# A graph layer's segment sums with the one-hots' number row in a PSUM bank and one bank less for the sums

## The chip, the cores and the metric

One core of a Trainium2 chip runs the whole program as one launch. The metric is device time in microseconds of one execution. Three executions of the kernel before were timed; one more was profiled.

## The reference, cut to what matters

```
xn = layernorm(x)                                   # 3125 nodes, 256 features
proj_f = einsum('ni,rio->rno', xn, Wf)              # 16 relations, each way
m_f = (proj_f[etypes, src] + bias_f) * norm_f[:, None]
m_forward = segment_sum(m_f, dst, num_segments=n)   # 53125 edges
m_backward = the same with Wb, and src and dst exchanged
x = x + (2 * xn @ loop_weight + self_bias + m_forward + m_backward) + mixer(xn)
x = x + experts(layernorm(x))                       # 8 experts, top 2
```

The change touches the two segment sums alone: for each destination node, the rows of all its edges are added up, and the degree with them.

## The kernel before, in words

**The sums.** The edges are sorted on the chip by destination and laid out in 440 tiles of 128 edges each way (`TE`; 416 gathers of 128 rows, `EC`, fill them). Tile number n goes from 0 to 439 forward and from 440 to 879 backward. For each tile:

- GpSimd gathers 128 rows of 256 numbers from a projected table in HBM into a ring of 32 slots (`gather`, L755, an indirect DMA whose 128 row numbers stand in SBUF). Gather m reuses a slot and so waits for the sums that read it.
- VectorE makes a 128x128 one-hot matrix that says which of the 128 nodes of a bin each edge belongs to. `onehots` (L764) makes four at once: 512 comparisons a partition of a row of numbers 0 to 127 (`iota`, a slice of the constants `cst` in SBUF) with four columns of node numbers (`loc`, in `arena`, SBUF too). There is room for eight one-hots.
- TensorE multiplies one-hot and rows into a PSUM bank (`sum_tile`, L789). Of the first 416 forward tiles every second one is split: ScalarE copies the rows rounded (`high_half`, L826), VectorE subtracts to get the rest (`low_half`, L834), and two matmuls on rounded halves replace the one (L785, L786).
- VectorE adds the bank to the bin's accumulator in SBUF, 257 columns, at an address that it reads from a table (`add_sums`, L854). The one-hots of later tiles are issued inside this loop, after every fourth add.

**The banks.** PSUM has eight banks, `ps[0]` to `ps[7]`. `sum_bank(n)` deals the sums out: while the sort of the backward edges still holds banks 2 and 3 (n below `WIDE` = 283), they go round `NARROW`, three banks; after that round `SEG`, four. `user[n]` is the sum that had the bank last; before sum n starts, TensorE waits until that sum has been added (`s_ac`):

```
        NARROW, SEG = (1, 6, 7), (2, 3, 6, 7)
            if user[n] is not None:
                e.wait_ge(s_ac, user[n] + 1)
```

**What lies around.** Each engine has one queue in program order, written out by hand. From 424 us on, TensorE alternates a slot of the backward projection (`project`, L696, four 512-column passes) with two or three forward sums, and with a piece of the backward sort (L603) in every second or third slot. VectorE's part of a slot is, in this order: one or more steps of the sort's one-hots (`edge_onehots`, L520, L525, L529), the low halves of tiles that come next, the adds of this slot's sums. From about 1045 us the mixer takes the place of the projection (row tiles of keys and queries, then keys, attention, MLP), still with two to nine sums in each of its steps; the sums end at 1718 us. Then come the router and the experts (L2046, L2057), which the change does not touch.

Before the first one-hots VectorE clears `kmax` (L1281) and waits for the end of the forward projection (`s_pj`). Bank 7 holds totals of the sort until `edge_places(1)` has read them, just ahead of that. Its last use is by the transposes of the router, long after the last one-hot. In the mixer's first loop VectorE adds two sums, then the rest of the row tile's sums, then it adds the loop product (`loop_added`, L1306); after the last row tile it takes a maximum over what TensorE transposed (L1335).

Of the kernel before, what the change touches and what calls it, by code (L numbers as in the profile page):

```python
# [4 lines left out]
P = 128  # L5
NT = 25
# [98 lines left out]
def build(nc, a, out):  # L105
# [12 lines left out]
    with ctx:  # L118
# [15 lines left out]
        def sems(name, n, whole=False):  # L134
            return [sem(f"{name}{i}", whole) for i in range(n)]
# [16 lines left out]
        ps = [ctx.enter_context(nc.psum_tensor(f"bank{i}", [P, 512], f32)) for i in range(8)]  # L152
        ident, iota = cst[:, C_ID:C_ID + P], cst[:, C_IOTA:C_IOTA + P]
        tri, ones = cst[:, C_TRI:C_TRI + P], cst[:, C_ONE:C_ONE + P]
        pid = cst[:, C_TOK:C_TOK + 1]

        def ar(off, n, rows=P):
            return arena[0:rows, off:off + n]
# [30 lines left out]
        V = Engine(None, nc.vector, s_v)  # L189
# [5 lines left out]
        vec, act, pe = nc.vector, nc.scalar, nc.tensor  # L195
# [538 lines left out]
        lo = [half_t[:, HB * (C + 2) + j * C:HB * (C + 2) + (j + 1) * C] for j in range(HB)]  # L734
        msg_all = ar(R2, RING * W)
        acc = [ar(ACCF, NT * W), ar(R1, NT * W)]
        NARROW, SEG = (1, 6, 7), (2, 3, 6, 7)
        s_ga = sems("gather", GS)
        s_oh, s_sm, s_ac, s_ones, s_zf, s_zb, s_hi, s_lo, ldx_again = (sem(n) for n in
            ("onehots", "segment_mm", "accumulated", "ones_set", "zero_forward", "zero_backward", "high_halves",  # L740
# [17 lines left out]
        oh_all = onehot[:, :].rearrange("p (j c) -> p j c", c=P)  # L758
        four = [P, 4, P]

        def onehots(n):

            b, c = n % OHS, n % TE
            vec.tensor_tensor(oh_all[:, b:b + 4, :], iota.unsqueeze(1).broadcast_to(four),  # L764
                              loc[n // TE][:, c:c + 4].unsqueeze(2).broadcast_to(four),
                              ALU.is_equal).then_inc(s_oh, 1)

# [69 lines left out]
        def load_columns(n):  # L837

            t = n % TE
            _, at = nc.values_load_multi_w_load_instructions(  # L840
                gmapi[n // TE][0:1, t:t + 4], engines=(vec.engine,), min_val=0, max_val=(NT - 1) * W,
                skip_runtime_bounds_check_because="edge_places clamps the tile to NT - 1 before it multiplies by W")
            column.update((n + i, v) for i, v in enumerate(at))

        def add_sums(e, lo, hi):

            for n in range(lo, hi):
                d = n // TE
                if n == 0:
                    load_columns(0)  # L850
                e.wait_ge(s_sm, n + 1)
                V.wait(s_ac, n)
                to = acc[d][:, ds(column.pop(n), W)]
                vec.tensor_tensor(to, to, ps[sum_bank(n)][:, 0:W], ALU.add).then_inc(s_ac, 1)  # L854
                if n % 4 == 1 and n + 3 < 2 * TE:
                    load_columns(n + 3)
                if n % 4 == 3 and n + OHS - 3 < 2 * TE:
                    onehots(n + OHS - 3)
# [14 lines left out]
        def sum_bank(n):  # L873

            return NARROW[n % len(NARROW)] if n < WIDE else SEG[n % len(SEG)]
# [5 lines left out]
        M1E, KME, M2E, MCE, M3E, M4E = (TE + n for n in (111, 123, 162, 169, 215, 220))  # L881

        def rows_upto(t):
            return TE - LEFT + 8 * t if t <= 3 else TE + (M1E - TE) * (t - 3) // (NT - 3)
# [182 lines left out]
        with nc.Block() as block:  # L1067
# [172 lines left out]
            def _(e):  # L1240
# [38 lines left out]
                edge_slots(0)  # L1279
                edge_places(1)  # L1280
                V.mark(vec.memset(kmax[:, :], -3.0e38))  # L1281
                e.wait_ge(s_pj, SLOTS)
                for n in range(0, OHS, 4):
                    onehots(n)
# [15 lines left out]
                def loop_added(t):  # L1300

                    x1 = X1[:, ds(t * C, C)]
                    e.wait_ge(s_lp, t + 1)
                    if t == XT:
                        e.wait_ge(ldx_again, 16)
                    vec.scalar_tensor_tensor(x1, ps[1][:, 0:C], 2.0, x1, ALU.mult, ALU.add).then_inc(s_la, 1)  # L1306
# [10 lines left out]
                for t in range(NT):  # L1317
                    kv = kq[t % 3][:, 0:C]
                    qv = kq[t % 3][:, C:2 * C].rearrange("p (h s) -> p h s", s=HD)
                    e.wait_ge(s_kqc, t + 1)  # L1320
                    V.wait(s_kmx, t)
                    V.link(vec.tensor_reduce(rmax, qv, AX.X, ALU.max))
                    vec.tensor_tensor(kmax[:, :], kmax[:, :], kv, ALU.max).then_inc(s_kmx, 1)
                    vec.tensor_tensor(qv, qv, rmax.unsqueeze(2).broadcast_to([P, HEADS, HD]),
                                      ALU.subtract).then_inc(s_q, 1)
                    if t == 3:
                        e.wait_ge(s_zb, 1)
                    add_sums(e, rows_upto(t), rows_upto(t) + 2)
                    if t + 1 < NT:
                        if t > 0:  # L1330
                            q_rest(t - 1)
                        add_sums(e, rows_upto(t) + 2, rows_upto(t + 1))
                    loop_added(t)
                e.wait_ge(s_xp, K1)
                V.link(vec.tensor_reduce(kmT, ps[0][:, 0:C].rearrange("p (c n) -> p c n", c=2), AX.X, ALU.max))  # L1335
                for c in range(2):
                    ts(dg[c], ident, kmT[:, c:c + 1], ALU.mult).then_inc(s_xv, 1)
                add_sums(e, rows_upto(NT - 1) + 2, M1E + 3)
                q_rest(NT - 2)
                e.wait_ge(s_xp, K3)  # L1340
                V.link(vec.tensor_copy(kmb, ps[1][:, 0:C]))
# [768 lines left out]
```

## Time and profile before

| what | value |
|---|---|
| median of three runs | 2212.04 us (2211.57 to 2217.29) |
| profiled execution, its time | 2213.87 us |
| profiled execution, its span | 2212.10 us |
| TensorE matmuls busy | 1980.3 us, 90% of the span |
| VectorE busy | 1219.6 us, 55% |
| GpSimd busy | 994.1 us, 45% |
| ScalarE busy | 680.1 us, 31% |

PE is TensorE's matmuls, PEld its weight loads, DVE is VectorE, ACT ScalarE, POOL GpSimd. Shares are averages over stages with different limits; the stage that matters here runs from 424 to 1718 us. A row such as `A <- B` in a table of waits says that A stood idle and that B ended last before it went on; "remote" or "another core or an unknown queue" is a semaphore whose sender the profile did not find, and "issue" is a wait for nothing that it shows.

### The profile page before, as it was taken

How to read it: one execution, taken by the hardware profiler on the slowest of the kernel's cores; microseconds unless marked ns; L12 is line 12 of the kernel's file. 1: busy time of each engine (PE TensorE's matmuls, PEld its weight loads, DVE VectorE, ACT ScalarE, POOL GpSimd, SP SyncE). 2: the span in 40 equal slices, each digit the busy share in tenths (PEclk: the TensorE clock that was granted, in tenths of full speed). 3: DMA queues.
4: the chain of work that ended last, by engine and by line, in shares of the span. 5: the costliest groups of instructions: out<-in, count | busy, mean ns of one | idle time of the engine just before them, and what ended most of it. 6: DMA issues, size and time to landing. Idle time of an engine off the chain costs nothing.

```text
span 2212.1 us, 28547 instructions
## 1 busy us (share of the span) xinstructions
PE 1980.3 (90%) x8235; PEld 1345.8 (61%) x8235; DVE 1219.6 (55%) x2692; ACT 680.1 (31%) x1470; POOL 994.1 (45%) x967
## 2 busy tenths in 40 slices
PE   7999999889999998888788787899989669999998
PEld 3456544355555555444455455677778668888897
DVE  4999960177777775544676655645545841111111
ACT  2333333233333233323332121222222552222233
POOL 0000000356766766665556665666664113333332
PEclk9999999989999999999898899999999579999999
DMA  7432336445555555655544444333322374444473
GB/s 274 166 131 103 121 158 233 164 154 180 180 169 182 179 177 177 188 173 176 171 140 142 136 139 126 93 91 89 91 86 58 135 287 120 112 121 122 121 191 88
DMA packets 135876, 328.74 MB, mean 149 GB/s; under 512 B 24593, under 2 KB 66865, under 8 KB 134449
## 3 DMA queue, kind: packets, MB, share of 16 engines
q1 hardware_dynamic: 81744, 201.34, 25.0%
q0 software_dynamic: 50688, 123.79, 22.0%
q10 hardware_dynamic: 3296, 1.80, 0.3%
q8 instruction: 74, 1.21, 0.2%
q14 instruction: 74, 0.60, 0.1%
HBM read 198.13 MB, written 128.71 MB: 148 GB/s over the span
## 4 chain that ended last, share of the span: by engine, by line
PE 73%; DVE 9%; issue 6%; another core or an unknown queue 4%; ACT 3%; DMA 2%; DVEq 1%; POOL 1%; SPq 0%; ACTq 0%; POOLq 0%
PE bank L696 24%; PE bank L789 11%; PE bank L2046 9%; PE bank L2057 9%; PE bank L1966 4%; PE bank L1975 4%; DVE arena L854 3%; PE bank L603 2%; PE bank L785 1%; PE bank L786 1%; PE bank L1904 1%; PE bank L1943 1%; DVE arena L415 1%; POOL arena L755 1%
## 5 line engine op out<-in xcount | busy, mean ns | idle before, releaser
L696 PE MATMUL bank<-arena,work 128*128 128x512 f32 x1600 | 739.2, 598 | 12.4 <-issue 6.5
L854 DVE TENSOR_TENSOR arena<-arena,bank 128x257 f32 x880 | 370.0, 420 | 374.1 <-PE bank L789 161.3
L755 POOL DMA_INDIRECT arena<-table_bwd,arena x416 | 409.7, 985 | 243.6 <-PE bank L789 102.2
L755 POOL DMA_INDIRECT arena<-table_fwd,arena x416 | 422.2, 1015 | 201.8 <-issue 97.3
L696 PEld LDWEIGHTS bank<-arena,work 128*128 128x128 f32 x1600 | 292.9, 190 | 289.6 <-issue 272.1
L789 PE MATMUL bank<-arena,onehot 128*128 x1344 | 404.8, 400 | 44.5 <-issue 25.3
L689 ACT ACTIVATE arena<-bank 128x512 f32<-128x512 f32 x400 | 238.8, 597 | 541.5 <-PE bank L696 421.6
L789 PEld LDWEIGHTS bank<-arena,onehot 128*128 128x128 f32 x1344 | 241.9, 196 | 122.0 <-issue 95.4
L1790 ACT ACTIVATE arena<-bank,work 128x256 f32<-128x256 f32 (+1 forms) x280 | 120.6, 431 | 286.2 <-PE bank L2046 279.5
L764 DVE TENSOR_TENSOR onehot<-cst,arena 128x512 fp32r<-128x512 f32 x220 | 150.7, 685 | 97.9 <-PE bank L696 97.9
L2046 PE MATMUL bank<-xn,arena 128*128 128x256 f32 (+1 forms) x1120 | 202.2, 339 | 0.0
L1106 POOL DMA_INDIRECT out<-xn,work x56 | 89.5, 1598 | 249.7 <-DVE xn L199 182.8
L1582 DVE TENSOR_TENSOR xn<-bank,work 128x256 f32<-128x256 f32 x56 | 23.8, 425 | 321.5 <-PE bank L2057 321.5
L2057 PE MATMUL bank<-arena 128*128 x896 | 199.0, 379 | 0.0
L2046 PEld LDWEIGHTS bank<-xn,arena 128*128 128x128 f32 x1120 | 178.4, 192 | 16.7
L2057 PEld LDWEIGHTS bank<-arena 128*128 128x128 f32 x896 | 169.2, 190 | 22.4
L1072 POOL MEMSET arena<- 128x6425 f32 x1 | 5.5, 5454 | 316.0 <-DVE gmap_bwd L200 316.0
L785 PE MATMUL bank<-halves,onehot 128*128 128x258 f32 x208 | 99.7, 479 | 43.9 <-issue 24.7
L826 ACT ACTIVATE halves<-arena 128x256 fp32r x208 | 86.3, 415 | 143.4 <-DMA arena<-table_fwd,arena 96.8
L834 DVE TENSOR_TENSOR halves<-arena,halves 128x256 fp32r<-128x256 f32 x208 | 88.0, 424 | 64.3 <-issue 30.5
L1966 PE MATMUL bank<-arena 128*128 128x256 f32 (+1 forms) x416 | 105.2, 374 | 12.5 <-ACT arena L1741 7.5
L1975 PE MATMUL bank<-arena 128*128 128x256 f32 x400 | 106.0, 387 | 9.3 <-ACT arena L1741 8.2
(330 smaller groups left out, 1949.5 us busy)
## 6 DMA issues: line engine op xcount, KB each, us to landing
table_fwd<-arena SPq DMA_DIRECT2D x100, 512.0 KB
table_bwd<-arena SPq DMA_DIRECT2D x100, 512.0 KB
arena<-in_W SPq DMA_DIRECT2D x35, 1024.0 KB
arena<-in_W SPq DMA_DIRECT2D x2, 4096.0 KB, 14.1
arena<-table_fwd,arena POOLq DMA_INDIRECT x416
arena<-table_bwd,arena POOLq DMA_INDIRECT x416
work<-x_transposed SPq DMA_DIRECT2D x50, 128.0 KB
mix_rows<-arena SPq DMA_DIRECT2D x25, 256.0 KB
```

Source lines behind the costliest of these rows:

```text
L689: act.activation(ar(STG0 + s % 8 * 512, 512), ps[4 + s % 2][:, :], ACT.Copy).then_inc(s_po, 1)
L696: last = pe.matmul(ps[4 + s % 2][:, :], xT[t % 2][:, k * P:(k + 1) * P], ar(W_off[d] + k * 4096 + c * 512, 512), start=(k == 0), stop=(k = ...
L755: e.indirect_dma_start(msg[m % RING][:, 0:C], None, table[d], bass.IndirectOffsetOnAxis(ap=idx[d][:, j:j + 1], axis=0)).then_inc(s_ga[m % ...
L764: vec.tensor_tensor(oh_all[:, b:b + 4, :], iota.unsqueeze(1).broadcast_to(four), loc[n // TE][:, c:c + 4].unsqueeze(2).broadcast_to(four), ...
L785: pe.matmul(ps[sum_bank(n)][:, 0:C + 2], oh[n % OHS], hi[i % HB], start=True, stop=False)
L789: pe.matmul(ps[sum_bank(n)][:, 0:W], oh[n % OHS].bitcast(f32), msg_all[:, ds(place.pop(n), W)], start=True, stop=True).then_inc(s_sm, 1)
L854: vec.tensor_tensor(to, to, ps[sum_bank(n)][:, 0:W], ALU.add).then_inc(s_ac, 1)
L1790: act.activation(hT7[u % 2][:, j * C:j * C + n], ps[1 + j % 4][:, 0:n], ACT.Gelu, bias=aux[u % AR][:, 4 + j:5 + j]).then_inc(s_c7, 1)
L1966: last = pe.matmul(ps[4 + j % 2][:, 0:n], ar(W1T_off + k * HID + j * P, P), z2T[:, k * C:k * C + n], start=(k == 0), stop=(k == 1))
L1975: pe.matmul(bank, hT[:, j * C + u * P:j * C + (u + 1) * P], ar(W2T_off + j * C, C), start=(j == 0), stop=False)
L2046: last = pe.matmul(ps[1 + j % 4][:, 0:n], w1b[u % 4][:, k * HID + j * P:k * HID + (j + 1) * P], xT7[u % 2][:, k * C:k * C + n], start=(k = ...
L2057: last = pe.matmul(ps[5 + t % 2][:, 0:C], h, arena[:, ds(x * 2048 + (WE2 + j * C), C)], start=(j == 0), stop=(j == 7))
```

## The change

The row of numbers is copied once into columns 0 to 127 of bank 7, and the one-hots read it there. Bank 7 leaves both rounds: `NARROW` has two banks, `SEG` three. As three sums now fit ahead of the adds and not four, VectorE takes a third add ahead of the loop product in the last row tile of the mixer's first loop, and one less behind it.

```diff
+        iota_ps = ps[7][:, 0:P]
...
-        NARROW, SEG = (1, 6, 7), (2, 3, 6, 7)
+        NARROW, SEG = (1, 6), (2, 3, 6)
...
-            vec.tensor_tensor(oh_all[:, b:b + 4, :], iota.unsqueeze(1).broadcast_to(four),
+            vec.tensor_tensor(oh_all[:, b:b + 4, :], iota_ps.unsqueeze(1).broadcast_to(four),
...
                 V.mark(vec.memset(kmax[:, :], -3.0e38))
+                V.link(vec.tensor_copy(iota_ps, iota))
...
-                    add_sums(e, rows_upto(t), rows_upto(t) + 2)
+                    add_sums(e, rows_upto(t), rows_upto(t) + (2 if t + 1 < NT else 3))
...
-                add_sums(e, rows_upto(NT - 1) + 2, M1E + 3)
+                add_sums(e, rows_upto(NT - 1) + 3, M1E + 3)
```

How the instructions stand on the engines, where the steps lie. TensorE's queue in the forward sums, tiles 176 to 179, before (L789 and the pair L785, L786 are sums; L696 is the projection; "ISA" and TENSOR_LOAD set addresses):

```order
L789 ISA
L789 MATMUL bank7<-arena,onehot 128x257
L696 MATMUL bank5<-arena,work 128x512 x2
L785 MATMUL bank1<-halves,onehot 128x258
L786 MATMUL bank1<-halves,onehot 128x256
L803 TENSOR_LOAD work
L789 ISA
L789 MATMUL bank6<-arena,onehot 128x257
L785 MATMUL bank7<-halves,onehot 128x258
L786 MATMUL bank7<-halves,onehot 128x256
```

The same place after the change, two source lines lower:

```order
L790 ISA
L790 MATMUL bank1<-arena,onehot 128x257
L697 MATMUL bank5<-arena,work 128x512 x2
L786 MATMUL bank6<-halves,onehot 128x258
L787 MATMUL bank6<-halves,onehot 128x256
L804 TENSOR_LOAD work
L790 ISA
L790 MATMUL bank1<-arena,onehot 128x257
L786 MATMUL bank6<-halves,onehot 128x258
L787 MATMUL bank6<-halves,onehot 128x256
```

The order is the same. Tiles 176, 177, 178 and 179 had banks 7, 1, 6 and 7; now they have 1, 6, 1 and 6.

VectorE's queue ahead of the first one-hots, at the end of the backward sort's places (`gmap_bwd`), before:

```order
L199 TENSOR_SCALAR gmap_bwd<-gmap_bwd 1x440
L200 TENSOR_SCALAR gmap_bwd<-bank3 1x440
L1281 MEMSET kmax 128x256
L764 TENSOR_TENSOR onehot<-cst,arena 128x512 x2
L520 TENSOR_TENSOR arena<-arena 128x648
```

and after:

```order
L200 TENSOR_SCALAR gmap_bwd<-gmap_bwd 1x440
L201 TENSOR_SCALAR gmap_bwd<-bank3 1x440
L1282 MEMSET kmax 128x256
L1283 COPY bank7<-cst 128x128
L765 TENSOR_TENSOR onehot<-bank7,arena 128x512 x2
L521 TENSOR_TENSOR arena<-arena 128x648
```

One copy of 128 columns is new, and the one-hots read `bank7` in place of `cst`.

VectorE's queue at the end of the mixer's last row tile, from its first add (L854) past the loop product (L1306), before:

```order
L854 ISA
L854 TENSOR_TENSOR arena<-arena,bank3 128x257
L840 TENSOR_LOAD gmap_bwd
L854 ISA
L854 TENSOR_TENSOR arena<-arena,bank6 128x257
L1306 SCALAR_TENSOR_TENSOR X1<-bank1,X1 128x256
L1335 TENSOR_REDUCE small<-bank0 128x2
L199 TENSOR_SCALAR work<-cst,small 128x128 x2
L854 ISA
L854 TENSOR_TENSOR arena<-arena,bank7 128x257
```

and after (from the second add on):

```order
L855 ISA
L855 TENSOR_TENSOR arena<-arena,bank6 128x257
L841 TENSOR_LOAD gmap_bwd
L855 ISA
L855 TENSOR_TENSOR arena<-arena,bank2 128x257
L855 ISA
L855 TENSOR_TENSOR arena<-arena,bank3 128x257
L765 TENSOR_TENSOR onehot<-bank7,arena 128x512
L1308 SCALAR_TENSOR_TENSOR X1<-bank1,X1 128x256
L1337 TENSOR_REDUCE small<-bank0 128x2
```

A third add, and the one-hots that follow every fourth add, now stand ahead of the loop product and of the maximum (L1335, now L1337).

## Rows read from the trace of the kernel before

**Rows 1.** The page's chain that ended last, shares of the span by engine.
```profile
PE 73%; DVE 9%; issue 6%; another core or an unknown queue 4%; ACT 3%; DMA 2%; DVEq 1%; POOL 1%; SPq 0%; ACTq 0%; POOLq 0%
```

**Rows 2.** Busy time by stretch: start:end, length, then PE, PEld, DVE, ACT, POOL (count).
```profile
424.00:850.00 426.00, 382.96 (x1552) 219.68 (x1550) 306.63 (x717) 136.00 (x299) 289.32 (x284) 0.98 0.56 174
850.00:1410.00 560.00, 453.14 (x1593) 282.84 (x1592) 331.67 (x842) 158.43 (x353) 349.33 (x356) 0.93 0.50 153
1410.00:1720.00 310.00, 287.11 (x1328) 238.67 (x1326) 160.89 (x353) 72.90 (x153) 189.18 (x191) 0.99 0.29 82
```

**Rows 3.** Waits of PE from 424 to 1410 us: total us, times, longest.
```profile
PE bank L789 <- DVE arena L854: 17.9, 15, 3.2
...
PE bank L785 <- DVE halves L834: 10.7, 12, 1.6
...
PE bank L785 <- DVE arena L854: 7.9, 6, 2.8
```

**Rows 4.** Timeline, 694 to 703 us: start, duration, engine, line, count, idle before.
```profile
696.13 0.59 PE L789 MATMUL bank<-arena,onehot 128*128 x2
696.16 0.42 DVE L854 TENSOR_TENSOR arena<-arena,bank 128x257 f32 x1 [1.70 <-remote]
...
697.88 0.68 PE L785 MATMUL bank<-halves,onehot 128*128 128x258 f32 x1
...
698.44 0.42 DVE L854 TENSOR_TENSOR arena<-arena,bank 128x257 f32 x1 [1.12 <-remote]
...
701.45 0.36 PE L785 MATMUL bank<-halves,onehot 128*128 128x258 f32 x1 [1.65 <-DVE halves L834]
...
702.33 0.41 DVE L854 TENSOR_TENSOR arena<-arena,bank 128x257 f32 x1
```

**Rows 5.** Timeline, 428 to 430 us: the first sum that starts too early, and the add.
```profile
428.47 0.60 PE L789 MATMUL bank<-arena,onehot 128*128 x2
...
428.60 0.42 DVE L854 TENSOR_TENSOR arena<-arena,bank 128x257 f32 x1
```

**Rows 6.** Timeline, 1407.7 to 1409 us: one of the last before 1410 us.
```profile
1407.80 0.42 DVE L854 TENSOR_TENSOR arena<-arena,bank 128x257 f32 x1
...
1408.18 1.07 PE L789 MATMUL bank<-arena,onehot 128*128 x2
```

**Rows 7.** Waits of DVE from 424 to 1410 us.
```profile
DVE arena L854 <- remote: 75.2, 35, 13.0
DVE arena L854 <- PE bank L789: 51.9, 53, 3.6
DVE arena L854 <- PE bank L786: 36.3, 31, 3.8
```

**Rows 8.** Waits of DVE from 1410 to 1720 us.
```profile
DVE arena L854 <- PE bank L789: 109.4, 104, 3.5
```

**Rows 9.** Groups of instructions: busy us, mean ns of one, idle us before.
```profile
L755 POOL DMA_INDIRECT arena<-table_fwd,arena x416 | 422.2, 1015 | 201.8 <-issue 97.3 <-PE bank L786 37.8 <-PE bank L789 35.2
L755 POOL DMA_INDIRECT arena<-table_bwd,arena x416 | 409.7, 985 | 243.6 <-PE bank L789 102.2 <-issue 94.9 <-remote 34.2
...
L854 DVE TENSOR_TENSOR arena<-arena,bank 128x257 f32 x880 | 370.0, 420 | 374.1 <-PE bank L789 161.3 <-remote 91.4 <-DVE arena L854 43.1
...
L764 DVE TENSOR_TENSOR onehot<-cst,arena 128x512 fp32r<-128x512 f32 x220 | 150.7, 685 | 97.9 <-PE bank L696 97.9
...
L1418 DVE TENSOR_TENSOR X<-X,xn 128x512 f32<-128x512 f32 (+1 forms) x13 | 8.7, 671 | 0.5
L1417 DVE TENSOR_TENSOR X<-X,bank 128x512 f32<-128x512 f32 (+1 forms) x13 | 8.6, 661 | 0.0
```

**Rows 10.** Timeline, 608.5 to 610.5 us: a one-hot and two gathers.
```profile
608.64 0.69 DVE L764 TENSOR_TENSOR onehot<-cst,arena 128x512 fp32r<-128x512 f32 x1
608.77 1.38 POOL L755 DMA_INDIRECT arena<-table_fwd,arena  x1 [0.30 <-issue]
```

**Rows 11.** Waits of POOL from 424 to 1410 us.
```profile
POOL arena L755 <- issue: 150.0, 483, 1.2
```

## The prediction

> **What bounds the kernel now.** I read the chain that ended last first: TensorE holds 73% of it, VectorE 9%, and 4% is an unknown sender [rows 1]. GpSimd holds 1%. Whatever frees GpSimd is therefore worth little unless it brings TensorE something sooner. Then I took the busy time by stretch, since only the sums between 424 and 1720 us are touched [rows 2]. From 424 to 850 us TensorE is busy for 383 of 426 us, and VectorE for 307 us before the pauses between its adds are counted: two engines, both nearly full, coupled by three banks. From 850 to 1410 us TensorE is busy for 453 of 560 us with four banks between. From 1410 to 1720 us TensorE has 287 of 310 us and VectorE half the stretch: VectorE is ahead there. Last came the waits for adds, which are the price of the present number of banks: TensorE stands 17.9 + 7.9 = 25.8 us for them up to 1410 us [rows 3].
>
> Between sum and add lies a delay that the busy times don't show. In the sample [rows 4], VectorE idles for 1.70 us with its sender unknown and begins an add at 696.16, while TensorE begins a sum two tiles further at 696.13. VectorE runs about two sums behind, and the banks hide that.
>
> **The change, part by part.**
>
> *One bank less.* Before, a sum waits for the add three tiles back (four from tile 283 on); after, for the add two (three) back. The sample shows the price. Tile 176 starts at 696.13; with two banks it needs the add of tile 174, which runs from 696.16 to 696.58: 0.45 us short. Tile 177 starts at 697.88 and needs the add that ends at 698.86: 0.98 us. Tile 179 starts at 701.45 and needs the one that ends at 702.74: 1.29 us [rows 4]. These don't add up: once TensorE has slipped by 0.45 us, tile 177 is short by 0.53 us more, and after three of them the slip is 1.29 us. I read the same difference, start of a sum less end of the add that it would need, from the records of L785, L789 and L854. Up to 1410 us, 273 of 656 sums are short, by 227 us in all, the first at 428.47 by 0.55 us [rows 5], one of the last at 1408.18 by 0.04 us [rows 6]: 0.35 us a sum on average. From 1410 us on, 18 of 220 are short, by 8.6 us: 0.04 us a sum.
>
> How often is such a slip paid? As long as VectorE works off a backlog, one slip covers the sums that follow. It is paid again once VectorE has waited for a sum, because from there its adds move back together with TensorE. Those waits are counted: 35 + 53 + 31 = 119 up to 1410 us [rows 7], 104 after [rows 8]. So the estimate is 119 x 0.35 = 42 us and 104 x 0.04 = 4 us, 46 us together. Not all of it reaches the end. TensorE is idle for 43 + 107 = 150 us up to 1410 us [rows 2], 26 of them for adds; the other 124 us, 13% of the stretch, are waits such as that for a low half (10.7 us, [rows 3]), in which a slip can disappear. I take off 15%: **39 us**. The ends: zero, if nearly every slip falls into those 124 us; and 119 x 0.83 = 99 us, if a slip always costs what the short sums lack on average (227 / 273).
>
> *The one-hots' price.* 220 of them take 685 ns [rows 9]. No row has this operation on a bank. The nearest pair is the 512-column add at the end of the mixer, 661 ns with one operand in a bank and 671 ns with both in SBUF [rows 9]: 10 ns less. I take 220 x 0.010 = **2 us** off VectorE. The ends: 0, and 24 ns (to 661), so 5 us. The Trainium skill (VectorE: DVE Perf Modes, section on the TRN2 errata) speaks against this step: its table charges 120 cycles plus columns for an operand in PSUM and 58 plus columns for SBUF, so a one-hot would grow by 62 cycles, an estimate of 65 ns, and all of them by 14 us; with all of that on the path the median would be 2259 us instead of 2243. The pair of rows above has it the other way round, and I go by the rows.
>
> *GpSimd's gathers.* A gather whose start meets no such work takes 0.95 us (the usual length in the records of L755); the mean is 1.015 us forward and 0.985 us backward [rows 9]. In the sample a gather begins 0.13 us into a one-hot and takes 1.38 us instead; the one-hot ends at 609.33 and the gather at 610.15, 0.82 us later [rows 10]. Of the 832 gathers, 88 end 0.82 us after the end of a one-hot in this way, and what they lose sums to 22 us; other VectorE work on two operands costs the rest of the 45 us (416 x 0.07 + 416 x 0.04) and stays. If a one-hot with one operand in a bank lets the gather pass, GpSimd gains those 22 us. 483 of its gathers up to 1410 us follow directly on the one before [rows 11], so lateness is carried on; but the chain gives GpSimd 1% [rows 1] and its queue still idles for 202 + 244 us [rows 9]. I put a quarter on the path: **6 us**. The ends are 0 and 22 us. The Trainium skill (SBUF — State Buffer, section "Who interferes with whom") has the rule that a VectorE instruction with two SBUF inputs contends with a GpSimd instruction that reads SBUF, and that one with at most one doesn't; the sample agrees with its first half, and no run here yet shows the second.
>
> *The small edits.* The copy into bank 7 precedes the first one-hots, which wait 97.9 us for TensorE [rows 9]; it has a quarter of their columns, under 0.69 us, and is hidden (without that cover it would cost that). The third add in the last row tile puts one add and one set of one-hots, 0.42 + 0.69 us [rows 9], ahead of the loop product and the maximum; behind those stand the add of the next sum and TensorE, so at most 1.1 us once, and as the same work is then missing behind it I count 0. No transfer and no wait on the queues of SyncE or GpSimd is moved.
>
> **The sum.** 39 - 2 - 6 = +31 us on the profiled execution's 2213.9 us: 2245 us. The median of the runs lies 1.8 us under that execution, so 2243 us.
>
> **The rivals.**
>
> *Faster: the gathers were the real clock.* If sums wait for gathers more than the banks show, 22 us of GpSimd and 2 to 5 us of VectorE come off, and the slips fall into idle time: 2212 - 25 = 2187 us at best, 2200 us if TensorE still slips by half of its lowest likely 25 us. For it: 483 gathers back to back [rows 11]. Against it: GpSimd idles for 446 us and has 1% of the chain. It decides if the 88 lengthened gathers feed TensorE directly and the slips stay under 25 us. Chance 0.12. The Trainium skill's rule on two SBUF inputs (SBUF — State Buffer, section "Who interferes with whom"), if nothing else counted, would lead here.
>
> *No change.* Slips and gains cancel: about 25 us of slips left against as much gain, or both near zero: 2212 us, within 0.3% (6.6 us, about what a measurement of this kernel can tell from no change). Chance 0.12.
>
> *Much slower.* VectorE's queue is in order, and a low half that waits for a gather holds up the adds behind it; that gather waits for a sum some tiles back. With fewer banks the loop closes sooner, and each slip delays the next gather: 99 + 4 us, less 3 us of gains, 2312 us. For it: the 1.65 us wait for a low half in the sample [rows 4]. Against it: the longest recorded wait for one is 1.6 us and they sum to 10.7 us [rows 3]. Chance 0.10.
>
> *The change doesn't do what it says:* the gathers lose their 22 us to a one-hot that still reads `loc` from SBUF. That takes 6 us out of the sum: 2249 us, inside the forecast.
>
> **How the numbers follow.** The forecast, slower by 7 to about 80 us, has 0.66 with the last case in it. Slower by over 0.3%: 0.66 + 0.10 = 0.76; within 0.3%: 0.12; faster: 0.12. The range for 8 in 10 leaves out the lower part of the faster case and the top of the much slower one: 2204 to 2296 us. Alone, the slower forecast runs from 2219 to 2290 us.
>
> **What would show it.** Right: TensorE's waits for adds (L789 and L785 on the add) grow from 26 us to some 65 us up to 1410 us and hardly at all after; the stretch from 424 us to the last sum, 1294 us now, grows by about 30 us while what follows keeps its length; one-hots at 661 to 685 ns; the gathers' means fall to about 0.99 and 0.96 us. Wrong: those waits stay near 26 us, then the backlog was not what it seems; or gathers keep their means, or one-hots take 0.75 us. If the sums end sooner than before, the gathers were the clock.

## The result, and the profile after

The changed kernel takes 2235.46 us at the median of ten executions, the kernel before 2211.83 us on the same chip: a ratio of 1.0103, 95% interval 1.0083 to 1.0123, or 22.8 us more. The forecast was 2243 us. The profiled execution took 2231.53 us, with a span of 2229.4 us, 17.3 us over that of before. In code after the change line numbers are higher: by one up to the copy into bank 7, by two behind it.

The chain that ended last, by engine, beside [rows 1]: TensorE's share rose from 73% to 76%, GpSimd's fell from 1% to nothing.

```profile
PE 76%; DVE 10%; issue 6%; another core or an unknown queue 4%; ACT 2%; DMA 1%; DVEq 1%; POOL 0%; ACTq 0%; POOLq 0%
```

Stretches of equal clock time, as in [rows 2], don't hold the same work once one kernel falls behind. So both traces are cut here at the starts of the sums of tiles 0, 283, 416, 660 and at the last sum (tile 879). First before, then after: start:end, length, then the busy time of PE, PEld, DVE, ACT and POOL, the granted clock, the DMA share and GB/s.

```profile
424.30:855.60 431.30, 385.51 (x1558) 220.84 (x1555) 311.25 (x730) 137.32 (x302) 293.63 (x287) 0.98 0.56 174
855.60:1051.40 195.80, 168.65 (x527) 90.70 (x528) 98.36 (x234) 62.45 (x133) 124.79 (x127) 0.98 0.57 177
1051.40:1410.70 359.30, 282.35 (x1061) 191.30 (x1060) 229.17 (x597) 95.06 (x218) 220.85 (x226) 0.90 0.46 139
1410.70:1718.50 307.80, 285.82 (x1323) 237.87 (x1323) 159.34 (x349) 72.20 (x153) 188.48 (x191) 0.99 0.29 83
```

```profile
424.90:870.20 445.30, 390.94 (x1557) 224.68 (x1555) 312.50 (x731) 135.56 (x301) 287.42 (x287) 0.96 0.54 170
870.20:1066.50 196.30, 170.41 (x530) 92.22 (x529) 97.25 (x232) 61.86 (x134) 121.04 (x126) 0.96 0.56 176
1066.50:1429.00 362.50, 289.87 (x1062) 189.77 (x1061) 229.61 (x597) 94.77 (x218) 214.95 (x227) 0.90 0.45 138
1429.00:1736.90 307.90, 284.98 (x1322) 237.18 (x1321) 159.87 (x350) 72.38 (x152) 181.57 (x190) 0.99 0.28 82
```

The reader is to see that 14.0 of the 17.8 us that the sums take longer lie in the first stretch, where three banks became two, and 3.7 us in the next two, where four became three. The last stretch is 0.1 us longer. In the first, TensorE's idle time (length less busy) went from 45.8 to 54.4 us, by 8.6; and its busy time rose by 5.4 us for the same matmuls, while the granted clock fell from 0.98 to 0.96.

TensorE's waits after the change, in two parts that split at 860 us (total us, times, longest), beside [rows 3]; first 424 to 860 us:

```profile
PE bank L790 <- DVE arena L855: 28.6, 17, 12.0
PE bank L786 <- DVE arena L855: 8.0, 7, 2.1
PE bank L790 <- issue: 6.1, 11, 1.2
```

and 860 to 1430 us:

```profile
PE bank L790 <- issue: 34.2, 18, 7.1
PE bank L790 <- DVE arena L855: 27.6, 21, 4.1
```

Here a name misleads. Waits for adds (L790 and L786 on L855) sum to 28.6 + 8.0 + 27.6 = 64.2 us up to 1430 us, 60 us if the count ends at 1410 us, where before showed 25.8 us [rows 3]: close to the 65 us that the prediction named. But the longest, 12.0 us, was there before under another name. The timelines of both kernels show it, before first:

```profile
447.44 0.42 DVE L854 TENSOR_TENSOR arena<-arena,bank 128x257 f32 x1 [12.96 <-remote]
447.97 0.55 PE L785 MATMUL bank<-halves,onehot 128*128 128x258 f32 x1 [12.56 <-issue]
```

```profile
447.97 0.42 DVE L855 TENSOR_TENSOR arena<-arena,bank 128x257 f32 x1 [12.50 <-remote]
448.64 1.22 PE L790 MATMUL bank<-arena,onehot 128*128 x2 [12.03 <-DVE arena L855]
```

In both, VectorE stands idle for some 13 us with an unknown sender, and TensorE with it. Before, TensorE's wait counts as "issue"; with two banks it meets the semaphore of an add and counts as a wait for adds. Without it the waits for adds are 48 us up to 1410 us, so they grew by 22 us, not by 34.

GpSimd's gathers and the one-hots, with the pair of 512-column adds, beside [rows 9] (busy us, mean ns, idle us before):

```profile
L756 POOL DMA_INDIRECT arena<-table_fwd,arena x416 | 412.3, 991 | 225.5 <-issue 95.6 <-PE bank L787 56.6 <-PE bank L790 47.6
L756 POOL DMA_INDIRECT arena<-table_bwd,arena x416 | 396.9, 954 | 259.2 <-PE bank L790 129.7 <-issue 87.8 <-remote 28.8
...
L765 DVE TENSOR_TENSOR onehot<-bank,arena 128x512 fp32r<-128x512 f32 x220 | 150.4, 684 | 98.1 <-PE bank L697 98.1
...
L1420 DVE TENSOR_TENSOR X<-X,xn 128x512 f32<-128x512 f32 (+1 forms) x13 | 8.8, 678 | 0.4
L1419 DVE TENSOR_TENSOR X<-X,bank 128x512 f32<-128x512 f32 (+1 forms) x13 | 8.6, 661 | 0.0
```

The gathers are 24 and 31 ns shorter at the mean, 22.7 us of busy time together, as the prediction worked out; and GpSimd's idle time before them rose by 39.3 us, from 445.4 to 484.7 us. So GpSimd waits longer by more than the gathers won; the part that TensorE ends grew most. The one-hots kept their length.

### The profile page after: what moved, and what is told of

It reads as the page before. It is cut to its first block, busy times and chain, and to the rows that moved or that the text cites. A ratio compares the mean times of both kernels' runs of the same rounds, so it can differ in the third digit from the quotient of the medians.

```text
span 2229.4 us, 28549 instructions
## 1 busy us (share of the span) xinstructions
PE 1996.3 (90%) x8235; PEld 1350.7 (61%) x8235; DVE 1220.6 (55%) x2693; ACT 678.1 (30%) x1470; POOL 971.5 (44%) x967
## 4 chain that ended last, share of the span: by engine, by line
PE 76%; DVE 10%; issue 6%; another core or an unknown queue 4%; ACT 2%; DMA 1%; DVEq 1%; POOL 0%; ACTq 0%; POOLq 0%
PE bank L697 25%; PE bank L790 12%; PE bank L2048 9%; PE bank L2059 9%; PE bank L1968 4%; PE bank L1977 4%; DVE arena L855 3%; PE bank L604 2%; PE bank L1878 1%; PE bank L786 1%; PE bank L787 1%; DVE arena L416 1%; PE bank L1906 1%; PE bank L1945 1%
## 5 line engine op out<-in xcount | busy, mean ns | idle before, releaser
L697 PE MATMUL bank<-arena,work 128*128 128x512 f32 x1600 | 750.0, 606 | 5.1 <-issue 2.7
L855 DVE TENSOR_TENSOR arena<-arena,bank 128x257 f32 x880 | 369.8, 420 | 385.9 <-PE bank L790 175.6
L756 POOL DMA_INDIRECT arena<-table_fwd,arena x416 | 412.3, 991 | 225.5 <-issue 95.6
L756 POOL DMA_INDIRECT arena<-table_bwd,arena x416 | 396.9, 954 | 259.2 <-PE bank L790 129.7
L790 PE MATMUL bank<-arena,onehot 128*128 x1344 | 419.9, 406 | 100.0 <-DVE arena L855 57.7
L790 PEld LDWEIGHTS bank<-arena,onehot 128*128 128x128 f32 x1344 | 238.6, 197 | 197.4 <-issue 175.0
L765 DVE TENSOR_TENSOR onehot<-bank,arena 128x512 fp32r<-128x512 f32 x220 | 150.4, 684 | 98.1 <-PE bank L697 98.1
L2059 PE MATMUL bank<-arena 128*128 x896 | 199.0, 379 | 0.0
L786 PE MATMUL bank<-halves,onehot 128*128 128x258 f32 x208 | 103.1, 496 | 27.2 <-issue 14.7
L1968 PE MATMUL bank<-arena 128*128 128x256 f32 (+1 forms) x416 | 105.0, 374 | 11.5 <-ACT arena L1743 7.3
```

The costliest lines, as they stand in the source:

```text
L697: last = pe.matmul(ps[4 + s % 2][:, :], xT[t % 2][:, k * P:(k + 1) * P], ar(W_off[d] + k * 4096 + c * 512, 512), start=(k == 0), stop=(k = ...
L756: e.indirect_dma_start(msg[m % RING][:, 0:C], None, table[d], bass.IndirectOffsetOnAxis(ap=idx[d][:, j:j + 1], axis=0)).then_inc(s_ga[m % ...
L765: vec.tensor_tensor(oh_all[:, b:b + 4, :], iota_ps.unsqueeze(1).broadcast_to(four), loc[n // TE][:, c:c + 4].unsqueeze(2).broadcast_to(fou ...
L786: pe.matmul(ps[sum_bank(n)][:, 0:C + 2], oh[n % OHS], hi[i % HB], start=True, stop=False)
L790: pe.matmul(ps[sum_bank(n)][:, 0:W], oh[n % OHS].bitcast(f32), msg_all[:, ds(place.pop(n), W)], start=True, stop=True).then_inc(s_sm, 1)
L1968: last = pe.matmul(ps[4 + j % 2][:, 0:n], ar(W1T_off + k * HID + j * P, P), z2T[:, k * C:k * C + n], start=(k == 0), stop=(k == 1))
```

## The experiments

Each kernel was timed beside the kernel before on one chip; ratios are to that. The table gives the length of the four stretches of the sums in one profiled execution each, cut as above.

| kernel | tiles 0 to 282 | 283 to 415 | 416 to 659 | 660 to 879 | ratio (95%) |
|---|---|---|---|---|---|
| before | 431.3 | 195.8 | 359.3 | 307.8 | 1 |
| after | 445.3 | 196.3 | 362.5 | 307.9 | 1.0103 (1.0083 to 1.0123) |
| banks only | 447.4 | 200.2 | 362.1 | 306.3 | 1.0092 (1.0071 to 1.0112) |
| two banks in the first | 443.1 | 200.2 | 359.3 | 310.0 | 1.0060 (1.0037 to 1.0083) |
| three in the later | 431.1 | 198.5 | 364.2 | 309.8 | 1.0028 (1.0012 to 1.0045) |
| the same, row in a bank late | 431.2 | 199.0 | 362.4 | 309.5 | 1.0048 (1.0030 to 1.0067) |
| before, a memset a gather | 436.2 | 199.1 | 349.3 | 306.3 | 0.9975 (0.9957 to 0.9992) |
| before, two memsets | 459.2 | 213.5 | 350.8 | 325.8 | 1.0169 (1.0152 to 1.0186) |
| after, adds first | 440.5 | 200.4 | 364.7 | 309.4 | 1.0071 (1.0055 to 1.0087) |
| before, adds first | 438.3 | 198.5 | 359.6 | 309.0 | 1.0014 (0.9997 to 1.0031) |
| before, five banks in 283 to 415 | 430.6 | 198.0 | 358.7 | 304.4 | 0.9996 (0.9986 to 1.0006) |
| before, two banks in 283 to 415 | 436.7 | 203.3 | 359.6 | 310.2 | 1.0029 (1.0016 to 1.0042) |
| after, low halves on GpSimd | 478.6 | 209.5 | 369.1 | 317.8 | 1.0272 (1.0252 to 1.0292) |
| before, low halves on GpSimd | 489.1 | 216.5 | 365.3 | 309.0 | 1.0324 (1.0305 to 1.0343) |

The last row but two has the code of before up to tile 282 and still took 436.7 us there: a stretch of a single execution can be off by 5 us, and the ratios decide. The rows are of different chips and times, too: beside the last three of them and the two memsets the kernel before itself took 2229 to 2230 us at the median, beside the others 2212 to 2217 us.

**The banks alone.** The changed kernel with the row of numbers back in SBUF:

```
-            vec.tensor_tensor(oh_all[:, b:b + 4, :], iota_ps.unsqueeze(1).broadcast_to(four),
+            vec.tensor_tensor(oh_all[:, b:b + 4, :], iota.unsqueeze(1).broadcast_to(four),
-                V.link(vec.tensor_copy(iota_ps, iota))
```

> The bank part of the change alone: two and three banks for the sums, third add moved, the number row stays in SBUF. Theory (fewer banks cost some 20 to 30 us, the row in a bank gives a part back through GpSimd's gathers): slower than the changed kernel, 2240 to 2248 us, with the gathers' means back at 1015 and 985 ns and TensorE's waits for adds up to 1410 us near 60 us. Rival 1 (the row's place gives nothing at the end, as the gathers are covered): the changed kernel's time, 2235 us. Rival 2 (reading the row from a bank is itself what costs): near 2212 us.

It took 0.92% more than the kernel before, 20 us, where the whole change takes 1.03%. Its gathers:

```profile
L756 POOL DMA_INDIRECT arena<-table_fwd,arena x416 | 425.8, 1024 | 215.3 <-issue 96.2 <-PE bank L787 52.6 <-PE bank L790 38.0
L756 POOL DMA_INDIRECT arena<-table_bwd,arena x416 | 407.9, 981 | 251.0 <-PE bank L790 118.0 <-issue 93.6 <-remote 25.4
```

With the row in SBUF they take 1024 and 981 ns, with it in a bank 991 and 954. The gathers that the prediction counted, those that end 0.82 us after the end of a one-hot, are 82 in this trace (within 0.015 us), 21 us beyond 0.95 us each together; after the change there are none. So the row's place does shorten the gathers, and it is worth nothing that can be measured, as the first rival had it and not the theory: the two ratios differ by 0.11% with intervals of 0.2% each, and the 8 us (0.36%) that the prediction gave to one-hots and gathers together lie outside that. The loss is that of the banks.

**Which banks.** The row in SBUF, and only one of the two rounds cut; the third early add goes with the second:

```
-        NARROW, SEG = (1, 6, 7), (2, 3, 6, 7)
+        NARROW, SEG = (1, 6), (2, 3, 6, 7)
...
+        NARROW, SEG = (1, 6, 7), (2, 3, 6)
```

> Of the banks only the first round is cut, from three to two (sums below tile 283); the later round keeps four banks, the row stays in SBUF. Theory (the cost lies where TensorE and VectorE are both full, 424 to 867 us): 2226 to 2236 us, with tile 283 starting some 15 to 20 us later than before and the distance kept or partly given back to the last sum. Rival (each bank taken away costs alike): half of what the bank part alone costs, and the delay goes on growing after tile 283 only where the later round is cut.

> Of the banks only the later round is cut, from four to three (sums from tile 283 on), with the third add moved as the change does; the row stays in SBUF. Theory: small, 2213 to 2219 us, as the changed kernel loses some 4 us between tile 283 and the last sum. Rival (each bank costs alike): half of what the bank part alone costs, 2225 us or more.

0.60% and 0.28% add up to 0.88%, and both together cost 0.92%. By the middles of the intervals, two thirds of the loss come from the 283 tiles with two banks, one third from the 597 with three. With the first round cut, tile 283 starts 11 us later than before, for the 15 to 20 us expected.

**The row in a bank that is free.** Up to tile 282 three banks and the row in SBUF; then the row is copied to bank 7, and the sums go round three banks:

```
-        NARROW, SEG = (1, 6), (2, 3, 6)
+        NARROW, SEG = (1, 6, 7), (2, 3, 6)
-            vec.tensor_tensor(oh_all[:, b:b + 4, :], iota_ps.unsqueeze(1).broadcast_to(four),
+            vec.tensor_tensor(oh_all[:, b:b + 4, :], (iota_ps if n > WIDE + 4 else iota).unsqueeze(1).broadcast_to(four),
...
+                if n == WIDE - 1:
+                    V.e.wait_ge(s_ac, WIDE)
+                    V.link(vec.tensor_copy(iota_ps, iota))
```

> The first round keeps three banks and its one-hots read the row from SBUF; after tile 282 VectorE copies the row into bank 7, the later round has three banks, and the one-hots from tile 288 on read the bank. Theory (the later cut costs about 4 us, the row's place gives 2 to 5 us of GpSimd back there): 2208 to 2216 us, no change beyond 0.3%. Rival (gathers are on the path after 850 us): all of their gain there, some 13 us, shows: 2203 us or less.

The gathers of the backward half fell to 958 ns, and the time did not fall below that of the same banks without the row: 1.0048 against 1.0028, with intervals that overlap. The theory had expected no change beyond 0.3%; this too was missed.

**GpSimd's slack.** If GpSimd were on the path, more work on it would show. The kernel before with a small memset ahead of each gather, and with two:

```
+            nc.gpsimd.memset(idle_col, 0.0).then_inc(s_idle, 1)
+            e.wait_ge(s_idle, m + 1)
             e.indirect_dma_start(msg[m % RING][:, 0:C], None, table[d], bass.IndirectOffsetOnAxis(
```

> The kernel before, with a 128x16 memset into an unused strip of SBUF on GpSimd ahead of each of the 832 gathers, which also waits for that memset's own semaphore. Nothing is left out. It loads GpSimd with work that no other engine needs. My theory now: GpSimd waits for TensorE ahead of most gathers (its idle time before them is 445 us in the kernel before, 485 us after the change), and so its time is not on the path: the mean of the gathers stays near 1.0 us, the added time (832 times the memset's mean, 0.1 to 0.2 us, so 80 to 170 us of GpSimd's time) goes into that idle time, and the kernel takes 0 to 8 us more. Rival, on which the prediction's gather term rested: a quarter of GpSimd's time in this stretch stands on the path: 20 to 40 us more. If GpSimd is the real clock of the sums, 80 us or more.

> The kernel before with two of the small memsets ahead of each gather instead of one. Nothing is left out. With one, a gather and its memset (which it waits for) came every 1.35 us where GpSimd was free (0.95 us and 0.40 us), and the kernel was no slower; the sums go at 1.53 us a tile up to tile 283 (431.3 us) and 1.45 us a tile from there to the last (862.9 us for 597). Theory: GpSimd had slack until now and decides only once it needs longer for a tile than TensorE: with two memsets 0.95 and 0.80 make 1.75 us a tile, 0.2 to 0.3 us over the sums' pace, and the 832 gathers make the kernel 100 to 200 us longer; the waits of TensorE go over to the gathers' DMA. Rival: the memsets hide in waits that GpSimd has in any case, and the kernel takes under 40 us more.

With one memset, GpSimd's rows:

```profile
L759 POOL DMA_INDIRECT arena<-table_fwd,arena x416 | 422.3, 1015 | 124.8 <-POOL work L757 68.8 <-issue 56.0
L759 POOL DMA_INDIRECT arena<-table_bwd,arena x416 | 406.0, 976 | 125.5 <-POOL work L757 84.8 <-issue 40.7
L757 POOL MEMSET work<- 128x16 f32 x832 | 103.6, 124 | 95.2 <-PE bank L793 50.6 <-remote 18.9 <-DMA table_bwd<-arena 11.2
```

103.6 us of memsets, and the wait for each, vanish in the idle time; the kernel is 0.25% faster, less than the 0.3% that counts as a difference here. The gathers' own 6 us of the prediction can't be on such a path. That holds for the total: by the table the first two stretches took 8 us more, about what single executions differ by, and the third took 10 us less. With two memsets the third is shorter by 8.5 us too; why was not settled. The second memset is where the slack ends: the timeline of that kernel has a gather every 1.52 us where nothing holds it up,

```profile
700.55 0.95 POOL L760 DMA_INDIRECT arena<-table_fwd,arena  x1 [0.27 <-POOL work L758]
701.50 0.29 POOL L758 MEMSET work<- 128x16 f32 x2
702.07 0.95 POOL L760 DMA_INDIRECT arena<-table_fwd,arena  x1 [0.27 <-POOL work L758]
```

and TensorE's two largest waits are other ones than before (up to 1430 us):

```profile
PE bank L794 <- DMA arena<-table_bwd,arena: 47.9, 70, 1.3
PE bank L790 <- DVE halves L839: 42.9, 40, 2.4
```

The sums of before went at 431.3 / 283 = 1.52 us a tile. So GpSimd decides from about the point where it needs as long for a tile as TensorE, and TensorE's largest wait is now for a gather's transfer, as the theory had it. Its size was wrong: 38 us for the 100 to 200 expected, inside the rival's bound of 40. The second memset added 0.17 us to a tile (1.35 to 1.52 us) and not 0.40.

**The order in VectorE's queue.** In each slot the low halves stood ahead of the adds; here they stand behind, asked for a slot earlier, in the changed kernel and in the one before:

```
-                    for n in range(halves_upto(s - 1, 2), halves_upto(s, 2)):
+                    add_sums(e, forward_upto(s), forward_upto(s + 1))
+                    for n in range(halves_upto(s - 1, 3), halves_upto(s, 3)):
                         if n in rank:
                             low_half(e, n)
-                    add_sums(e, forward_upto(s), forward_upto(s + 1))
```

> The changed kernel with VectorE's order turned within each slot of the message loop: the adds of the sums first, the low halves of the tiles behind them (and asked for one slot earlier, so that they are no later for TensorE). Nothing is left out. Theory: the adds come late because they stand behind low halves and two-operand work in VectorE's queue, so with fewer banks TensorE finds its bank still full: here TensorE's waits for adds up to 1410 us fall from 60 us to under 45 us, and the kernel takes 5 to 12 us less than the changed kernel (ratio to the kernel before 1.005 to 1.008). Rival: the adds are late by the signal from TensorE and by VectorE's load as a whole, and the order within a slot moves the lateness only to the low halves: the waits for adds may fall, waits for low halves take their place, and the ratio stays at 1.009 to 1.012.

> The kernel before with the same turn of VectorE's order as the run beside it (adds first, low halves behind them and one slot earlier). Nothing is left out. Theory: with three and four banks TensorE waits only 26 us for adds, so there is little to win: 0 to 5 us less than the kernel before, and the difference between this run and the same turn on the changed kernel is 10 to 20 us. Rival: low halves become late: 5 us or more above the kernel before.

TensorE's waits up to 1430 us, the changed kernel first:

```profile
PE bank L790 <- DVE arena L855: 46.5, 32, 11.5
...
PE bank L786 <- DVE halves L835: 14.8, 19, 3.0
...
PE bank L786 <- DVE arena L855: 2.3, 2, 1.5
```

```profile
PE bank L785 <- DVE halves L834: 44.1, 36, 12.9
PE bank L789 <- DVE arena L854: 19.4, 11, 3.3
```

In the changed kernel the waits for adds fell from 64.2 to 48.8 us (11.5 of these the pause of above), those for low halves rose from 4.4 to 14.8, and the ratio is 1.0071: inside what the theory expected and lower than the changed kernel's 1.0103, though the intervals touch. In the kernel before there is no such gain, and the 0 to 5 us expected did not come; low halves become late, and the pause now goes by their name. That points to adds that stand behind low halves as a part of the loss, which the order trades for late low halves; it is not shown beyond the noise.

**VectorE's load.** The 208 low halves given to GpSimd, four gathers behind their own:

```
-            vec.tensor_tensor(lo[i % HB], msg_all[:, ds(low_at.pop(n), C)], hi[i % HB][:, 0:C],
+            nc.gpsimd.tensor_tensor(lo[i % HB], msg_all[:, ds(low_at.pop(n), C)], hi[i % HB][:, 0:C],
...
                 for m in range(EC):
                     gather(e, m)
+                    if m - 4 in rank:
+                        low_half(e, m - 4)
```

> The changed kernel with the 208 low halves of the split forward sums taken from VectorE (424 ns each, 88 us) and given to GpSimd, each four gathers behind its own tile's gather. Nothing is left out. Theory: the adds come late because VectorE's queue is full, so its load decides what a lost bank costs; TensorE's waits for adds up to 1410 us fall from 60 us to under 40 us and the kernel takes 8 to 20 us less than the changed kernel (ratio to the kernel before 1.001 to 1.007). Rival: the low half takes about 0.7 us on GpSimd, stands ahead of gathers that TensorE then waits for, or is itself late: the waits for low halves grow by 20 us or more and the kernel is no faster than the changed one (ratio 1.010 or more).

> The kernel before with the same 208 low halves given to GpSimd. Nothing is left out. Theory: with all its banks TensorE waited 26 us for adds and 11 us for low halves, so there is less to win: 0 to 12 us less than the kernel before (ratio 0.994 to 1.000), and less than the same move wins on the changed kernel. Rival: gathers or low halves become late: ratio above 1.003.

The rivals held, by far. On the changed kernel, TensorE's first wait, GpSimd's low halves and a piece of the sort's one-hots on VectorE, with the last two as they stand without the move:

```profile
PE bank L786 <- POOL halves L835: 73.1, 113, 2.3
```

```profile
L835 POOL TENSOR_TENSOR halves<-arena,halves 128x256 fp32r<-128x256 f32 x208 | 172.5, 830 | 6.0 <-ACT halves L827 2.0
```

```profile
L526 DVE TENSOR_TENSOR arena<-arena 128x648 f16<-128x648 f16 (+1 forms) x156 | 121.1, 791 | 5.5 <-issue 2.5 <-PE bank L604 2.3
```

```profile
L526 DVE TENSOR_TENSOR arena<-arena 128x648 f16<-128x648 f16 (+1 forms) x156 | 92.2, 606 | 4.3 <-PE bank L604 2.6 <-issue 0.6
L835 DVE TENSOR_TENSOR halves<-arena,halves 128x256 fp32r<-128x256 f32 x208 | 87.6, 423 | 56.9 <-issue 28.1 <-ACT halves L827 15.7 <-DVE arena L521 7.8
```

A low half takes 830 ns there instead of 423, and the one-hots of the sort (L526) grow from 606 to 791 ns. VectorE won little and the halves came late, so whether VectorE's load sets the price of a bank was not decided. The variant on the changed kernel is the faster of the two here (1.0272 against 1.0324). Its gathers take 982 and 956 ns at the mean, those of the other 1034 and 981; a row in a bank that pays once GpSimd is loaded would fit this, and no run shows it by itself.

**The number of banks.** In the kernel before, five and two banks for tiles 283 to 415 instead of four:

```
+            if WIDE <= n < TE - LEFT:
+                return (1, 2, 3, 6, 7)[n % 5]
...
+            if WIDE <= n < TE - LEFT:
+                return (3, 6)[n % 2]
```

> The kernel before with a fifth bank (bank 1) in the round of the sums from tile 283 to tile 415, which holds the gate products' place until then; the first of the later products waits until the adds of these sums are done. Nothing is left out. Theory: what a bank is worth falls fast with their number; from three to four in the wide stretch it was worth about 8 us in the runs before, a fifth gives 0 to 3 us less between tile 283 and tile 415. Rival: each bank gives the same: 4 us or more between these two tiles.

> The kernel before with two banks (3 and 6) instead of four in the round of the sums of tiles 283 to 415 alone. Nothing is left out. In this stretch four banks took 195.8 us, five 198.0 us, three 196.3 to 200.2 us. Theory: the price turns steep where two banks are left, as in the sums up to tile 282, where going from three to two cost 11 to 16 us for 283 tiles; for 133 tiles that makes 5 to 8 us: 201 to 206 us between the starts of sums 283 and 416, and a ratio of 1.002 to 1.004. Rival: the later stretch has enough other matmuls between the sums that two banks cost nothing either: under 200 us.

A fifth bank is worth nothing: 0.9996. With two, the rows of the first two stretches:

```profile
425.30:862.00 436.70, 388.34 (x1558) 221.58 (x1555) 310.80 (x729) 137.00 (x301) 292.12 (x286) 0.98 0.55 172
862.00:1065.30 203.30, 172.77 (x528) 91.44 (x528) 99.43 (x235) 61.91 (x134) 123.67 (x128) 0.97 0.55 171
```

203.3 us for tiles 283 to 415, where four banks took 195.8 to 200.2 us in four kernels and three 196.3 to 200.4 us in five; three and four can't be told apart in so short a stretch, and on this chip the kernel before itself took 0.8% longer. By the ratio two banks cost 0.29%, 6.5 us or 49 ns a tile, about what they cost in the first 283 tiles (13.3 us, 47 ns a tile): the theory's mark.

No version beat both kernels by more than the 0.3%.

## Why the forecast held, and which of its steps did not

**What bounds it.** Right: two nearly full engines coupled by the banks. The loss lies where the prediction put it, up to 1410 us; after that, 0.1 us for the 4 us forecast. From the first sum to the last it is 17.8 us where some 30 were named.

**The bank term, 39 us.** The mechanism was right and the size was not: the banks alone cost 0.92%, 20 us. Two steps of its sum failed. The first is the price of the slips, 42 us up to 1410 us: by names TensorE's waits for adds rose as forecast, but 12 us of that is the pause at 435 us, so the growth is 22 us. The second is the 15% taken off for what disappears: more did. TensorE's sums up to tile 282, before first (busy us, mean ns, idle us before):

```profile
L789 PE MATMUL bank<-arena,onehot 128*128 x284 | 89.3, 396 | 9.4 <-issue 6.6 <-DVE arena L854 2.6
L785 PE MATMUL bank<-halves,onehot 128*128 128x258 f32 x142 | 63.7, 448 | 31.7 <-issue 20.2 <-DVE halves L834 6.1 <-DVE arena L854 5.0
```

```profile
L790 PE MATMUL bank<-arena,onehot 128*128 x284 | 91.5, 404 | 38.7 <-DVE arena L855 28.6 <-issue 9.8
L786 PE MATMUL bank<-halves,onehot 128*128 128x258 f32 x142 | 66.1, 466 | 13.3 <-DVE arena L855 8.0 <-issue 3.0 <-DVE halves L835 2.2
```

The waits for adds rose from 7.6 to 24.6 us without the pause, by 17. The waits for low halves fell from 6.1 to 2.2 us in the meantime, and other waits by some 4 us; TensorE's idle time as a whole rose by 8.6 us. A TensorE that comes later finds the low half ready: that is the cover which the prediction named, and it took about half. From tile 283 to 659 waits for adds rose too, while TensorE's idle time fell, from 104.1 to 98.5 us.

Beside the waits stands a part that the sum did not have: TensorE's busy time for the same sums and products rose, by 5.4 us in the first stretch and by 9.3 us in the next two. In the first two stretches it goes with a lower granted clock, 0.98 before and 0.96 after (last section). In the third the clock is 0.90 in both, and 7.5 of these 14.7 us stand there; no run here shows why. So fewer banks are shown as the cause of the loss, and how it divides into waiting and slower matmuls is open in part.

**The one-hots' price, 2 us.** 684 ns for 685, 220 times: 150.4 us for 150.7, or 0.3 us. The nearest pair of rows, 661 and 671 ns before (678 now), had promised 10 ns. The table in the Trainium skill (VectorE: DVE Perf Modes, section on the TRN2 errata) charges 62 cycles more from PSUM than from SBUF; the 684 ns measured, with one of two operands in a bank, don't show them.

**The gathers, 6 us.** That the row in a bank frees the gathers is shown: 1024 and 981 ns with it in SBUF, 991 and 954 ns with it in a bank, everything else alike. It is the second half of the rule in the Trainium skill (SBUF — State Buffer, section "Who interferes with whom"), that a VectorE instruction with at most one SBUF input, outside the two-port modes, does not contend with GpSimd, and the means agree with it. The quarter on the path was wrong: nothing of it shows in the run of the banks alone, and a memset ahead of every gather cost nothing either. The 483 gathers that followed directly on one another [rows 11] were no sign of a full queue, as GpSimd had 445 us to spare.

**The small edits.** The third early add stands in every run with three banks in the later round, and so in all that this round was seen to cost; it was not tried by itself.

**The rivals.** *Faster, by the gathers:* ruled out by the interval; the memsets show why. *No change:* ruled out by the interval. *Much slower, by low halves that wait for gathers:* the waits for low halves fell; the runs with the low halves on GpSimd show what such lateness would cost, 73 to 89 us of waits and 2.7 to 3.2%. *The gathers keep their loss:* no, they lost 22.7 us of it.

The two errors had opposite signs: banks 39 forecast and 20 measured, one-hots and gathers -8 forecast and about none measured. That is why 31 us were forecast and 23 came: that the time lies so near the forecast is in part luck.

## What to carry to other kernels

Ask of a freed engine whether it has slack before its gain is counted: a small dummy instruction ahead of each of its operations answers that in one run, and two of them find where it starts to decide. Price a buffer taken away by how many are left: here the fifth was worth nothing for 133 tiles, the fourth some 0.3% for 597, the third 0.6% for 283. Before a growth of waits is read from their names, look for the longest in both traces, as a change can rename a wait that it did not make.

## What the runs showed of the hardware

**Behind some short waits the matmuls are slower.** In the changed kernel, after 2.11 us of idling for an add, a pass of matmuls takes longer; timeline of TensorE, then windows of 2 us with the granted clock as the third number from the end:

```profile
774.57 0.70 PE L790 MATMUL bank<-arena,onehot 128*128 x2 [2.11 <-DVE arena L855]
775.10 3.25 PE L697 MATMUL bank<-arena,work 128*128 128x512 f32 x4
777.36 1.21 PE L786 MATMUL bank<-halves,onehot 128*128 128x258 f32 x1
```

```profile
772.00:774.00 2.00, 0.45 (x3) 0.25 (x2) 1.82 (x5) 0.48 (x1) 0.75 (x2) 1.00 0.36 107
774.00:776.00 2.00, 1.43 (x4) 1.01 (x5) 1.34 (x4) 0.46 (x2) 1.69 (x2) 0.87 0.51 199
776.00:778.00 2.00, 2.00 (x4) 0.66 (x2) 1.23 (x3) 0.00 (x0) 1.01 (x2) 0.50 0.75 195
778.00:780.00 2.00, 2.00 (x7) 1.34 (x6) 1.08 (x3) 0.90 (x2) 0.94 (x1) 0.78 0.24 66
```

The clock stood at its upper level, 2.4 GHz, while TensorE idled, and fell to 0.50, the lower level of 1.2 GHz, shortly after it had gone on: the four passes took 3.25 us where four others, at 434.65 us, took 1.96. From 500 to 855 us there are five such falls after the change, each with 1.4 to 2.5 us of idle time in the 4 us window in which it begins. In the profiled execution of the kernel before there is none, and the granted clock is 1.00 throughout; its next fall begins at 857 us, behind 2.76 us of idle time. The longest wait for an add in that stretch was 1.5 us before, 2.5 us after.

Idle time of this size does not always bring a fall: windows of 4 us with 1.45 to 1.57 us of it, at 520, 564 and 700 us before, and with 1.50 and 1.75 us, at 748 and 840 us after, stayed at 1.00. Nor are falls a mark of two banks alone. With three banks for these tiles there are none in three traces (before, three in the later, row in a bank late) and two each in two others (five and two banks for tiles 283 to 415); with two banks there are five, six (banks alone) and three (two banks in the first). With the adds first it is one with two banks and two with three. So a longer wait can cost twice, once while TensorE stands and once behind; no run here separates the two.

**VectorE's work on two operands in SBUF took longer beside GpSimd's subtractions.** The subtraction of 128x256 took 830 ns on GpSimd against 423 on VectorE, and with the 208 of them on GpSimd the one-hots for the sort went from 606 to 791 ns.
